# A third of the large one-hot rows of a graph build made on GpSimd, with VectorE's number rows moved to PSUM

## The chip, the cores and the metric

One core of one Trainium2 chip runs the program. The metric is device time in microseconds (us) of one execution, from the first to the last instruction with what lies around them. The engines are named as in the profile: PE is TensorE (PEld its weight loads), DVE is VectorE, ACT is ScalarE, POOL is GpSimd, SP is SyncE, whose queue issues the large transfers.

## The reference

Four graph networks run one after the other on 3125 nodes with 128 features and 103,125 edges, sorted by their target node. Each ends in a residual sum and a layer norm:

```python
x = _layernorm(x + _L0_gnn_ref(x, edge_index, ...))                # sum over neighbours, two products
x = _layernorm(x + _L1_gnn_ref(x, src, dst, ...))                  # two rounds of mean over neighbours
x = _layernorm(x + _L2_gnn_ref(x, edge_index, edge_weight, ...))   # four rounds of weighted sums, tanh
x = _layernorm(x + _L3_gnn_ref(x, edge_index_t, edge_attr_6, ...)) # sum with edge attributes
```

Every one of the eight rounds needs, for each node, a sum over its neighbours: `segment_sum(x[src], dst)`, in L2 with a weight per edge.

## The kernel before

The 3125 nodes are 25 chunks of 125 (`NC`, `NP`). The kernel first builds, for each target chunk, dense matrices of edge counts and of edge weights against all sources, keeps them in DRAM (`count_mats`, `weight_mats`), and then does each round's neighbour sums as matrix products that read these matrices through a ring of four buffers. The change lies in the build; the rounds behind it (from about 247 us on) stay as they are.

**What the build does.** A target node has up to 64 slots, one per edge. For each slot a record holds the source node as two codes, `hi` (0 to 127) and `lo` (0 to 25), and two halves of the weight, with slots on the partitions after a turn through TensorE (`record_rows`, `record_columns`; the turned records are `hi_c`, `lo_c`, `w_c`). Two chunks, an odd and an even one, form a pair; their 2 x 63 node columns are `T` = 0 to 125. For each node the kernel makes a large one-hot row of 128 numbers from `hi` (`hot_hi`) and small ones of 26 numbers from `lo`, as they are and times the weight (`hot_lo`). Per node, TensorE multiplies the two (line 1720: four matmuls a node), which leaves the counts and weights of all sources in PSUM. ScalarE copies them to staging buffers (lines 1271 and 1272), and SP's queue writes these to DRAM.

**The loops.** There are 13 pairs (`PAIRS`), of which the first has its odd half only. VectorE works in three steps per pair (`STEP_AT` = 0, 42, 84, 126), each with its own buffers for the one-hots. A step is three instructions of `produce`: the small compare (line 799), the large compare (line 801), the multiply with the weights (line 805). Ahead of a step of the next pair it waits on `sums_ok` until TensorE has used the old contents of that step's buffers. TensorE and ScalarE work in units of 8 or 9 nodes (`UNIT_AT`, 15 units a pair: 0 to 7 for the even chunk, 8 to 14 for the odd one). A unit fills two PSUM banks, and there are three such pairs of banks (`SLOTS3`), so TensorE waits on `weights_out` until ScalarE has copied the unit three before. TensorE waits on `hots_ok` where a step begins. Between units, at 3, 5, 9, 11 and 13 (`LUMP_AT`), it also does ten matmuls for the neighbour sums of the first round (`sum_counts`, line 1693), which gather in PSUM bank 7 (`SUM_BANK`). Bank 6 is free in the build.

**What sets the order.** Every engine's order is written out by hand, and they wait for one another through semaphores only. GpSimd has little to do in the build: after the gathers of the records (line 573) and three rows of numbers (`iota_hi`, `iota_lo`, lines 576 to 580) it fills half of a staging buffer with zeros (line 608, `blank_ok`), for which TensorE waits ahead of its first sum (line 1726), and then waits for the last sum. All engines first read `mode`, which picks the fast path (`by_mode`, line 398).

Of the kernel before, what the change touches and what calls it, by code (L numbers as in the profile page):

```python
# [23 lines left out]
F16 = mybir.dt.float16  # L24
# [3 lines left out]
ALU = mybir.AluOpType  # L28
# [5 lines left out]
D = 128  # L34
NP = 125
NC = NODES // NP
SLOTS = 64
PAIRS = (NC + 1) // 2
# [9 lines left out]
LO = NC + 1  # L48
UNITS = 15
SLOTS3 = 3  # L50
TPC = (NP + 1) // 2
# [3 lines left out]
UNITS_TO = tuple(1 + max(u for u in range(UNITS) if UNIT_AT[u] < a) for a in STEP_AT[1:])  # L55
STEPS = len(STEP_AT) - 1
SUM_BANK = 7
LUMP_AT = (3, 5, 9, 11, 13)
LAST_BANK = 0
GRP = 4  # L60
# [42 lines left out]
def build_program(nc, x, edge_pairs, edge_w, dst_blocks, edge_feats, w, out):  # L103

    ctx = ExitStack()
    with ctx:
        def sb(name, shape, dt=F32):
            return ctx.enter_context(nc.sbuf_tensor(name, shape, dt))

        def sem(name):  # L110
            return ctx.enter_context(nc.semaphore(name))
# [140 lines left out]
        own_block = [at(112096 + 2048 * i, NP, [GRP, NP], F16) for i in range(2)]  # L252
        edge_part = sb("edge_part", [NP, (2 * GRP + 3) * D])
        edge_in = edge_part[:, :].rearrange("p (c f) -> p c f", f=D)
        EDGE_TERM = [edge_in[:, 0:4, :], edge_in[:, 4:8, :], at(104000, NP, [GRP, D]), at(141504, NP, [GRP, D]),
# [29 lines left out]
        def record_bank(b, n):  # L285

            return ps[:, b % 4, 0:n * TPC] if b < 12 else ps[:, 6, (b - 12) * TPC:(b - 12 + n) * TPC]

# [36 lines left out]
        dinv_in = sem("dinv_in")  # L325
        rows_in = sem("rows_in")
        wm_ok = sem("wm_ok")
        w1_ok = sem("w1_ok")
# [211 lines left out]
        def _(pool):  # L540
# [64 lines left out]
            def fast():  # L605

                pool.wait_ge(rec_ok, RECS)
                nc.gpsimd.memset(stg_c[0][:, 0], 0.0).then_inc(blank_ok, 1)
                pool.wait_ge(sums_ok, UNITS * PAIRS + SUMS_PAD)
                feats_v = edge_feats.rearrange("(a b) t -> a (b t)", b=SLOTS)  # L610
# [37 lines left out]
        def _(dve):  # L648
# [136 lines left out]
            def produce(q, u, first=0):  # L785
# [11 lines left out]
                if not first:  # L797
                    dve.wait_ge(sums_ok, UNITS * q + UNITS_TO[u] - UNITS + SUMS_PAD)
                v.tensor_tensor(eq.rearrange("p t (a j) -> p t a j", j=2), numbers(iota_lo, n, LO),
                                code(lo_c[:, bass.ds(q, 1), t0:t0 + n, :], LO), ALU.is_equal).then_inc(eq_ok, 1)  # L800
                v.tensor_tensor(hot_hi[u][:, e, :].rearrange("p t (a j) -> p t a j", j=2), numbers(iota_hi, n, 128),  # L801
                                code(hi_c[:, bass.ds(q, 1), t0:t0 + n, :], 128), ALU.is_equal)
                dve.wait_ge(eq_ok, STEPS * q + u + 1)
# [241 lines left out]
            def fast():  # L1045
                dve.wait_ge(iotas, 1)
                dve.wait_ge(col_ok, 4)
                dve.sem_inc(eq_ok, 1)
# [320 lines left out]
        def _(pe):  # L1369
# [307 lines left out]
            def fast():  # L1677
# [21 lines left out]
                def chunk(q, odd):  # L1699
                    counts = (stg_all[0:NP, bass.ds((q + 1) % 2, 1), 0:STG_C // 2].bitcast(F16)  # L1700
                              .rearrange("p a (j k t) -> p (a j) k t", j=2, k=NC))
                    for u in range(UNITS_OF[0], UNITS) if odd else range(0, UNITS_OF[0]):
                        if u == LUMP_AT[0]:
                            pe.wait_ge(counts_out, UNITS * q)
                        if u in LUMP_AT:
                            k0 = KCH * LUMP_AT.index(u)
                            sum_counts(q - 1, counts, range(k0, k0 + KCH))
                        if u == NO_UNITS + 1:
                            pe.wait_ge(col_ok, 12)
                        pe.wait_ge(weights_out, UNITS * q + u - SLOTS3 + 1 + OUT_PAD)  # L1710
                        bank = 2 * (u % SLOTS3)
                        for T in range(UNIT_AT[u], UNIT_AT[u + 1]):
                            step = sum(T >= a for a in STEP_AT) - 1
                            if T == STEP_AT[step] or T == TPC:
                                pe.wait_ge(hots_ok, STEPS * q + step + 1)
                            o, e = 2 * LO * (T - UNIT_AT[u]), T - STEP_AT[step]
                            for a, z in ((0, 2), (2, 3)):
# [135 lines left out]
```

## Time and profile before

| | |
|---|---|
| three runs | median 1078.72 us (1075.72 to 1081.35) |
| profiled execution | 1076.68 us, span 1074.9 us |
| busy in the span: PE | 1002.1 us (93%) |
| DVE | 521.0 us (48%) |
| ACT | 275.7 us (26%) |
| POOL | 90.0 us (8%) |
| mean granted TensorE clock | 0.993 |

Busy time is a mean over stages with different limits. The chain of work that ended last runs through TensorE for 87% of the span, mostly the rounds' products (lines 1591 and 1598); the build shows in it with line 1720 and line 1693 at 6% each. What a change in the build is worth has to be read from the build itself, by who waits for whom in it.

### The profile page before, as it was taken

What the parts mean: (1) busy time and instruction counts of PE and PEld (TensorE: products, weight loads), DVE (VectorE), ACT (ScalarE), POOL (GpSimd) and SP (SyncE); (2) the same over time, 40 slices, a digit from 0 to 9 for tenths busy, and PEclk for the clock granted to TensorE, in tenths of its full rate; (3) what the DMA queues carried; (4) which work ended last, traced back from release to release, by engine and by line L of the source; (5) the groups of instructions that cost most, each with busy time, mean ns of one, the idle gap of its engine ahead of it and who ended that gap; (6) DMA issues with size and microseconds to landing.
All of it is one profiled execution on the core that took longest, in us unless ns stands there. A gap on an engine that the chain in (4) does not pass through costs nothing.

```text
span 1074.9 us, 24651 instructions
## 1 busy us (share of the span) xinstructions
PE 1002.1 (93%) x10246; PEld 596.3 (55%) x10246; DVE 521.0 (48%) x1025; ACT 275.7 (26%) x561; POOL 90.0 (8%) x108
## 2 busy tenths in 40 slices
PE   0479999999999999999999999999999999999997
PEld 0367777777546556444465444564445644447454
DVE  7899999975422344211242332242233434345434
ACT  0889999995200000100000000000000001112100
POOL 4610000002131200000000000000000000000100
PEclk9999999999999999999999999999999999999999
DMA  8338778879898847887669786598765997745951
GB/s 254 83 100 342 322 323 345 328 323 375 259 363 338 319 183 287 334 330 265 233 244 418 284 312 244 194 409 335 299 243 207 355 387 267 300 154 210 417 207 34
DMA packets 60044, 301.61 MB, mean 281 GB/s; under 512 B 10634, under 2 KB 14620, under 8 KB 56413
## 3 DMA queue, kind: packets, MB, share of 16 engines
q1 hardware_dynamic: 56650, 291.26, 70.7%
q0 software_dynamic: 3344, 9.67, 2.8%
q8 instruction: 32, 0.52, 0.2%
q14 instruction: 18, 0.15, 0.0%
HBM read 238.05 MB, written 62.87 MB: 280 GB/s over the span
## 4 chain that ended last, share of the span: by engine, by line
PE 87%; DVE 3%; issue 3%; ACT 3%; POOL 1%; DMA 1%; ACTq 0%; DVEq 0%; SPq 0%
PE ps L1598 49%; PE ps L1591 19%; PE ps L1693 6%; PE ps L1720 6%; PE ps L1510 2%; PE ps L1554 2%; PE ps L1541 2%; POOL arena L573 1%; ACT arena L1272 1%; ACT arena L1271 1%; DVE arena L805 1%; DMA edge_table<-arena 1%; DMA arena<-in_edge_w 0%; PE ps L1449 0%; DVE arena L801 0%
## 5 line engine op out<-in xcount | busy, mean ns | idle before, releaser
L1598 PE MATMUL ps<-arena 125*128 125x500 f32 (+2 forms) x700 | 267.8, 537 | 0.0
L1598 PE MATMUL ps<-arena,parts_even 125*128 125x500 f32 (+2 forms) x700 | 267.5, 537 | 0.0
L1598 PEld LDWEIGHTS ps<-arena,parts_even 125*128 125x128 f32 x700 | 130.5, 188 | 125.8 <-issue 111.3
L1598 PEld LDWEIGHTS ps<-arena 125*128 125x128 f32 x700 | 130.3, 188 | 124.9 <-issue 110.4
L965 DVE TENSOR_TENSOR arena<-ps,arena 128x500 f32<-128x500 f32 (+2 forms) x28 | 17.4, 623 | 296.9 <-PE ps L1598 296.9
L1356 ACT ACTIVATE arena<-arena,bcol 128x500 f32<-128x500 f32 (+2 forms) x28 | 18.7, 667 | 482.4 <-DVE arena L968 482.4
L1591 PE MATMUL ps<-arena 125*128 125x500 f16 (+3 forms) x700 | 137.7, 352 | 1.0 <-DVE arena L965 0.9
L1271 ACT ACTIVATE arena<-ps 128x450 f16<-128x450 f32 (+1 forms) x187 | 116.2, 621 | 9.9 <-PE ps L1720 9.9
L1720 PE MATMUL ps<-arena 64*128 64x52 f16 (+1 forms) x6300 | 97.3, 176 | 18.5 <-ACT arena L1272 14.4
L801 DVE TENSOR_TENSOR arena<-arena 128x5376 f16<-128x5376 f16 (+1 forms) x38 | 110.8, 2914 | 0.0
L1272 ACT ACTIVATE arena<-ps 128x450 f32<-128x450 f32 (+1 forms) x187 | 109.5, 586 | 0.0
L1720 PEld LDWEIGHTS ps<-arena 64*128 64x128 f16 x6300 | 86.8, 93 | 35.9 <-ACT arena L1272 17.6
L1591 PEld LDWEIGHTS ps<-arena 125*128 125x128 f16 (+1 forms) x700 | 66.9, 96 | 66.9 <-issue 1.4
L1693 PE MATMUL ps<-arena,parts_even 125*128 x630 | 78.9, 270 | 0.9 <-issue 0.9
L613 POOL DMA_INDIRECT arena<-in_edge_feats,ptr x25 | 23.7, 948 | 660.4 <-DVE S L1026 472.6
L1591 PE MATMUL ps<-arena,parts_even 125*128 125x500 f16 (+3 forms) x350 | 69.3, 352 | 0.0
L1693 PEld LDWEIGHTS ps<-arena,parts_even 125*128 125x128 f16 x630 | 55.6, 96 | 8.9 <-issue 1.2
L1361 ACT ACTIVATE std<-mv,eps_col 125x4 f32<-125x4 f32 (+2 forms) x21 | 6.2, 297 | 194.3 <-DVE mv L817 194.3
L1591 PEld LDWEIGHTS ps<-arena,parts_even 125*128 125x128 f16 (+1 forms) x350 | 33.5, 96 | 31.7 <-issue 0.5
L805 DVE TENSOR_TENSOR arena<-arena 128x2184 f16<-128x2184 f16 (+1 forms) x38 | 48.4, 1273 | 0.0
L1401 PE MATMUL ps<-ident,arena 125*128 125x63 f16 x200 | 9.1, 219 | 32.8 <-DVEq L731 32.8
L880 DVE TENSOR_TENSOR arena<-ps,brow 125x512 f32<-125x512 f32 (+2 forms) x14 | 8.9, 634 | 46.3 <-PE ps L1510 46.3
(190 smaller groups left out, 731.9 us busy)
## 6 DMA issues: line engine op xcount, KB each, us to landing
arena<-weight_mats SPq DMA_DIRECT2D x20, 3250.0 KB, 11.6
arena<-weight_mats SPq DMA_DIRECT2D x20, 3000.0 KB, 10.1
arena<-count_mats SPq DMA_DIRECT2D x15, 3125.0 KB, 17.6
weight_mats<-arena SPq DMA_DIRECT2D x25, 1562.5 KB, 8.0
count_mats<-arena SPq DMA_DIRECT2D x25, 781.2 KB, 3.9
arena<-weight_mats SPq DMA_DIRECT2D x4, 2437.5 KB, 8.7
arena<-weight_mats SPq DMA_DIRECT2D x4, 2250.0 KB, 8.2
arena<-count_mats SPq DMA_DIRECT2D x3, 2343.8 KB, 13.0
```

The costliest lines, as they stand in the source:

```text
L613: nc.gpsimd.indirect_dma_start(attrs[c % 3].rearrange("p s t -> p (s t)"), None, feats_v, bass.IndirectOffsetOnAxis(ptr8[:, c:c + 1], 1)). ...
L801: v.tensor_tensor(hot_hi[u][:, e, :].rearrange("p t (a j) -> p t a j", j=2), numbers(iota_hi, n, 128), code(hi_c[:, bass.ds(q, 1), t0:t0 + ...
L805: v.tensor_tensor(hot_lo[u][:, 1:3, e, :].rearrange("p k t m -> p t k m"), eq.unsqueeze(2).to_broadcast([128, n, 2, LO]), both.unsqueeze(2 ...
L1271: s.activation(halves(stg_c), sums_of(u, 0), ACT.Copy).then_inc(counts_out, 1)
L1272: s.activation(halves(stg_w), sums_of(u, 1), ACT.Copy).then_inc(weights_out, 1)
L1510: ins = t.matmul(o, a, b[:, :], start=(i == 0 and not (general and r == 7)), stop=(i == len(terms) - 1), skip_group_check=(general and r = ...
L1541: t.matmul(ps[:, 4 + q % 2, 0:z - a], WT["L2_W"][:, :], XT[:, a:z], start=True, stop=True).then_inc(s2_done, 1)
L1554: ins = t.matmul(ps[0:NP, 2 + q % 2, c * D:c * D + D], XT[:, k:k + NP], WT["L2_Wphi"][:, :], start=True, stop=True)
L1591: ins = t.matmul(o, lhs, rhs, start=(not loop and k == 0 and j == 0), stop=(not loop and k == NC - 1 and j == 1))
L1598: ins = t.matmul(o, xs[:, k, :], rhs, start=(k == 0), stop=(k == NC - 1))
L1693: ins = t.matmul(o, parts_even[:, j, k, :], counts[:, :, k, :], start=(k == 0 and j == 0), stop=(k == NC - 1 and j == 1), skip_group_check ...
L1720: ins = t.matmul(ps[:, bank + j, o + (LO if a else 0):o + 2 * LO], hot_hi[step][rows, e, :], hot_lo[step][rows, a:z, e, :], start=(T == UN ...
```

## The change

GpSimd makes the large one-hot rows of the last 14 nodes of every step of 42 (`KEEP` = 28), with one instruction per node: it compares the row `iota_hi` with one number per partition. [...] VectorE's large compare covers the first 28 nodes of a step; its small compare and its multiply stay whole. VectorE reads both number rows from PSUM bank 6, to which it copies them at the start of the fast path; it waits for ScalarE's last copy of x out of that bank first (`xt0_ok`). The last record columns, which were in bank 6, move to bank 7, and TensorE therefore waits for all 16 of them (12 before), ahead of its first neighbour sums. TensorE waits for GpSimd's one-hots (`pool_hots_ok`) at node 28 of each step.

```diff
+KEEP = 28
...
-        edge_part = sb("edge_part", [NP, (2 * GRP + 3) * D])
+        edge_part = sb("edge_part", [128, (2 * GRP + 3) * D])
+        pool_codes = edge_part[:, 0:PAIRS * STEPS * (STEP_AT[1] - KEEP)].rearrange("p (q s e) -> p q s e", s=STEPS, e=STEP_AT[1] - KEEP)
...
-            return ps[:, b % 4, 0:n * TPC] if b < 12 else ps[:, 6, (b - 12) * TPC:(b - 12 + n) * TPC]
+            return ps[:, b % 4, 0:n * TPC] if b < 12 else ps[:, SUM_BANK, (b - 12) * TPC:(b - 12 + n) * TPC]
+
+        hi_numbers = ps[:, 6, 384:448].bitcast(F16)
+        lo_numbers = ps[:, 6, 448:448 + LO // 2].bitcast(F16)
...
             def fast():
 
+                def take_codes(u, a, z):
+
+                    nc.gpsimd.tensor_copy(pool_codes[:, a:z, u, :], hi_c[:, a:z, STEP_AT[u] + KEEP:STEP_AT[u + 1], 0]).then_inc(codes_ok, 1)
+
+                def hots(q, u, first):
+
+                    if not first:
+                        pool.wait_ge(sums_ok, UNITS * q + UNITS_TO[u] - UNITS + SUMS_PAD)
+                    for e in range(KEEP, STEP_AT[u + 1] - STEP_AT[u]):
+                        ins = nc.gpsimd.tensor_scalar(hot_hi[u][:, e, :], iota_hi,
+                                                      pool_codes[:, q, u, e - KEEP:e - KEEP + 1],
+                                                      None, ALU.is_equal)
+                    ins.then_inc(pool_hots_ok, 1)
+
+                pool.sem_inc(pool_hots_ok, 1)
+                pool.wait_ge(col_ok, 4)
+                for u in range(STEPS):
+                    take_codes(u, 0 if u else 1, 4)
+                pool.wait_ge(codes_ok, STEPS)
+                hots(0, 1, True)
                 pool.wait_ge(rec_ok, RECS)
                 nc.gpsimd.memset(stg_c[0][:, 0], 0.0).then_inc(blank_ok, 1)
+                hots(0, 2, True)
+                pool.wait_ge(col_ok, 16)
+                for u in range(STEPS):
+                    take_codes(u, 4, PAIRS)
+                pool.wait_ge(codes_ok, 2 * STEPS)
+                for q in range(1, PAIRS):
+                    for u in range(STEPS):
+                        hots(q, u, False)
                 pool.wait_ge(sums_ok, UNITS * PAIRS + SUMS_PAD)
...
+                m = min(n, KEEP - (t0 - STEP_AT[u]))
-                v.tensor_tensor(eq.rearrange("p t (a j) -> p t a j", j=2), numbers(iota_lo, n, LO),
+                v.tensor_tensor(eq.rearrange("p t (a j) -> p t a j", j=2), numbers(lo_numbers, n, LO),
                                 code(lo_c[:, bass.ds(q, 1), t0:t0 + n, :], LO), ALU.is_equal).then_inc(eq_ok, 1)
-                v.tensor_tensor(hot_hi[u][:, e, :].rearrange("p t (a j) -> p t a j", j=2), numbers(iota_hi, n, 128),
-                                code(hi_c[:, bass.ds(q, 1), t0:t0 + n, :], 128), ALU.is_equal)
+                v.tensor_tensor(hot_hi[u][:, e.start:e.start + m, :].rearrange("p t (a j) -> p t a j", j=2),
+                                numbers(hi_numbers, m, 128),
+                                code(hi_c[:, bass.ds(q, 1), t0:t0 + m, :], 128), ALU.is_equal)
...
             def fast():
                 dve.wait_ge(iotas, 1)
+                dve.wait_ge(xt0_ok, GROUPS)
+                v.tensor_copy(ps[:, 6, 384:448], at(116200, 128, [64]))
+                link(v.tensor_copy(ps[:, 6, 448:448 + LO // 2], at(116456, 128, [LO // 2])))
                 dve.wait_ge(col_ok, 4)
...
+                        if u == NO_UNITS + 1:
+                            pe.wait_ge(col_ok, 16)
                         if u in LUMP_AT:
                             k0 = KCH * LUMP_AT.index(u)
                             sum_counts(q - 1, counts, range(k0, k0 + KCH))
-                        if u == NO_UNITS + 1:
-                            pe.wait_ge(col_ok, 12)
...
+                            if T == STEP_AT[step] + KEEP:
+                                pe.wait_ge(pool_hots_ok, STEPS * q + step + 1)
```

On GpSimd, where the fast path begins, the kernel before has the number rows (lines 576 to 580), the reading of `mode` (401, 402), the blank fill (608) and then the gathers that wait for the end of the build (613):

```order
L576 IOTA arena 125x64
L578 IOTA arena 128x128
L580 IOTA arena 128x26
L401 TENSOR_LOAD mode
L401 ISA x2
L402 COMPARE_AND_BRANCH
L608 MEMSET arena 128x3125
L613 DMA arena<-in_edge_feats,ptr 128x512 x3
```

After the change the same place reads as follows; 616 is a copy of codes, 623 a one-hot row of one node, 635 the blank fill, 648 the gathers:

```order
L408 COMPARE_AND_BRANCH
L616 CAST edge_part<-arena 128x3x14
L616 CAST edge_part<-arena 128x4x14 x2
L623 TENSOR_SCALAR arena<-arena,edge_part 128x128 x14
L635 MEMSET arena 128x3125
L623 TENSOR_SCALAR arena<-arena,edge_part 128x128 x14
L616 CAST edge_part<-arena 128x9x14 x3
L623 TENSOR_SCALAR arena<-arena,edge_part 128x128 x504
L648 DMA arena<-in_edge_feats,ptr 128x512 x3
```

Three copies and 14 one-hot rows now stand ahead of the blank fill, and 518 rows and three more copies between it and the gathers.

On VectorE, at the start of its fast path, the kernel before goes from the degrees (line 778) and `mode` straight to the first compares of the build:

```order
L778 TENSOR_SCALAR degr<-S 125x25
L401 TENSOR_LOAD mode
L401 ISA x2
L402 COMPARE_AND_BRANCH
L799 TENSOR_TENSOR arena<-arena 128x546
L801 TENSOR_TENSOR arena<-arena 128x2688
```

After the change, with the waits named, two copies to PSUM (`ps`) stand ahead of the compares, which read `ps` (835 is the small compare, 837 the large one, 842 the multiply):

```order
L1085 COPY ps<-arena 128x64 [waits xt0_ok,iotas]
L1086 COPY ps<-arena 128x13
L835 TENSOR_TENSOR arena<-ps,arena 128x546 [waits dve_chain,col_ok]
L837 TENSOR_TENSOR arena<-ps,arena 128x896
L842 TENSOR_TENSOR arena<-arena 128x21x2x26 [waits eq_ok]
L835 TENSOR_TENSOR arena<-ps,arena 128x1092
L837 TENSOR_TENSOR arena<-ps,arena 128x3584
L842 TENSOR_TENSOR arena<-arena 128x42x2x26 [waits eq_ok]
```

The large compare of the first, half step went from 2688 columns to 896, that of a whole step from 5376 to 3584; the small compare (546 and 1092 columns) and the multiply kept their sizes.

## Rows read from the trace of the kernel before

The rows are in the order in which the prediction comes to them. The arena is one large SBUF buffer in which most tiles lie, `ps` is PSUM.

**Rows 1.** Stretches: microseconds and instructions busy of each engine, clock, DMA share, GB/s.
```profile
140.00:160.00 20.00, 17.95 (x804) 15.41 (x800) 19.67 (x14) 19.05 (x43) 0.00 (x0) 1.00 0.80 328
```

**Rows 2.** Waits in the build, 60 to 250 us: total, times, longest.
```profile
PE ps L1720 <- ACT arena L1272: 14.4, 36, 0.6
...
DVE arena L799 <- PE ps L1720: 2.6, 8, 0.3
PE ps L1720 <- DVE arena L805: 2.2, 2, 1.8
```

**Rows 3.** Timeline of VectorE, one pair: start, duration, instruction, idle time before.
```profile
149.52 0.73 DVE L799 TENSOR_TENSOR arena<-arena 128x1092 f16<-128x1092 f16 x1 [0.33 <-PE ps L1720]
150.17 2.95 DVE L801 TENSOR_TENSOR arena<-arena 128x5376 f16<-128x5376 f16 x1
153.03 1.29 DVE L805 TENSOR_TENSOR arena<-arena 128x2184 f16<-128x2184 f16 x1
154.24 0.72 DVE L799 TENSOR_TENSOR arena<-arena 128x1092 f16<-128x1092 f16 x1
...
164.08 0.73 DVE L799 TENSOR_TENSOR arena<-arena 128x1092 f16<-128x1092 f16 x1 [0.33 <-PE ps L1720]
```

**Rows 4.** Timeline of TensorE, the beat of the build.
```profile
77.73 0.62 PE L1720 MATMUL ps<-arena 64*128 64x52 f16 x36 [0.40 <-DVE arena L805]
...
79.48 1.07 PE L1720 MATMUL ps<-arena 64*128 64x52 f16 x72
...
92.30 0.62 PE L1720 MATMUL ps<-arena 64*128 64x52 f16 x36 [0.40 <-ACT arena L1272]
...
237.85 0.62 PE L1720 MATMUL ps<-arena 64*128 64x52 f16 x36 [0.39 <-ACT arena L1272]
```

**Rows 5.** Groups of VectorE by form: busy and mean, idle time before.
```profile
L880 DVE TENSOR_TENSOR arena<-ps,brow 125x512 f32<-125x512 f32 x10 | 6.9, 692 | 38.3 <-PE ps L1510 38.3
...
L838 DVE TENSOR_TENSOR parts_even<-arena,parts_even 125x512 f16<-125x512 f32 x5 | 3.5, 693 | 0.2
```

**Rows 6.** Timeline of VectorE behind the build, beside GpSimd.
```profile
265.94 1.54 DVE L1018 TENSOR_TENSOR arena<-x_buf,arena 125x512 f16<-125x512 f32 x1
...
270.64 0.69 DVE L1018 TENSOR_TENSOR arena<-x_buf,arena 125x512 f16<-125x512 f32 x1
...
273.59 0.56 DVE L995 TENSOR_TENSOR arena<-ps,brow 125x384 f32<-125x384 f32 x1 [1.98 <-PE ps L1510]
```

**Rows 7.** Timeline of GpSimd, first 60 us.
```profile
2.27 0.29 POOL L561 TENSOR_SCALAR_AFFINE_SELECT ident<-ident 128x128 f32<-128x128 f32 x1 [0.17 <-POOL W L559]
...
49.11 0.25 POOL L578 IOTA arena<- 128x128 f16 x1
49.30 0.17 POOL L580 IOTA arena<- 128x26 f16 x1
55.36 2.70 POOL L608 MEMSET arena<- 128x3125 f16 x1 [5.88 <-DVE mode L781]
```

**Rows 8.** Groups of GpSimd by form, over the whole span.
```profile
L632 POOL TENSOR_TENSOR arena<-ident,own_more 125x250 f16<-125x250 f16 x2 | 1.2, 606 | 0.0
```

**Rows 9.** Timeline of GpSimd behind the build.
```profile
265.87 1.07 POOL L636 TENSOR_TENSOR arena<-arena 125x500 f16<-125x500 f16 x1 [16.05 <-DMA arena<-count_mats]
266.89 1.47 POOL L632 TENSOR_TENSOR arena<-ident,own_more 125x500 f16<-125x500 f16 x1
273.51 1.06 POOL L636 TENSOR_TENSOR arena<-arena 125x500 f16<-125x500 f16 x1 [5.15 <-DMA arena<-count_mats]
```

**Rows 10.** Timeline of TensorE, first sums and last sums.
```profile
59.26 0.62 PE L1720 MATMUL ps<-arena 64*128 64x52 f16 x36 [1.50 <-DVE arena L805]
...
63.56 0.46 PE L1720 MATMUL ps<-arena 64*128 64x52 f16 x24 [1.79 <-DVE arena L805]
...
243.95 1.07 PE L1720 MATMUL ps<-arena 64*128 64x52 f16 x72
```

**Rows 11.** Timeline of VectorE, first one-hots.
```profile
58.07 0.72 DVE L805 TENSOR_TENSOR arena<-arena 128x1092 f16<-128x1092 f16 x1
```

More of the change, by code:

```diff
@@ L252, in build_program @@
         own_block = [at(112096 + 2048 * i, NP, [GRP, NP], F16) for i in range(2)]
-        edge_part = sb("edge_part", [NP, (2 * GRP + 3) * D])
-        edge_in = edge_part[:, :].rearrange("p (c f) -> p c f", f=D)
+        edge_part = sb("edge_part", [128, (2 * GRP + 3) * D])
+        pool_codes = edge_part[:, 0:PAIRS * STEPS * (STEP_AT[1] - KEEP)].rearrange("p (q s e) -> p q s e", s=STEPS, e=STEP_AT[1] - KEEP)
+        edge_in = edge_part[0:NP, :].rearrange("p (c f) -> p c f", f=D)
         EDGE_TERM = [edge_in[:, 0:4, :], edge_in[:, 4:8, :], at(104000, NP, [GRP, D]), at(141504, NP, [GRP, D]),
@@ L326, in build_program @@
         rows_in = sem("rows_in")
+        codes_ok = sem("codes_ok")
+        pool_hots_ok = sem("pool_hots_ok")
         wm_ok = sem("wm_ok")
```

## The prediction

> **What bounds the kernel now.** The change touches one stage, the build of the adjacency matrices, in which the span runs from about 59 to 245 us; I read that stage alone, first by engine, then by who waits for whom, then one period of it instruction by instruction. In a 20 us stretch [rows 1] VectorE is busy for 19.67, ScalarE for 19.05 and TensorE for 17.95 us: three engines look like the bound at once, so busy time decides nothing. The waits do [rows 2]: over the whole build TensorE waits 14.4 us for ScalarE's copies out of PSUM and 2.2 us, twice only, for VectorE's one-hots, while VectorE waits 8 times for TensorE to give back a one-hot buffer. The engine that would be relieved is therefore not late: it runs ahead until its three buffers are full. One period shows why [rows 3]: the three VectorE instructions of a step start 0.65, 2.86 and 1.21 us apart, 4.72 us a step, 14.16 a pair of chunks; but the next pair begins 14.56 us after the last, after a 0.33 us wait for TensorE. TensorE's own beat [rows 4] is 14.57 us from 77.73 to 92.30, with the wait put down to VectorE in the first row and to ScalarE in the next, and (237.85 - 92.30) / 10 = 14.56 from there on. It is set by TensorE and ScalarE handing three pairs of PSUM banks to and fro, and it held already in the period whose first row still names VectorE. So I expect nothing from VectorE's relief after 77.73; what is open is the start, and whether the new division of work keeps up.
>
> **The steady part, edit by edit.** GpSimd takes 14 of the 42 large one-hots of a step, one instruction each. VectorE's large compare shrinks from 5376 to 3584 columns. The old one spends 2.86 us on 5376 [rows 3], 0.53 ns a column. At that rate the new one takes 1.92 us, the step 0.65 + 1.92 + 1.21 = 3.78, the pair 11.3 of 14.56 us. Whether it keeps that rate with the number row in PSUM no row of before shows, since VectorE reads only 4-byte numbers from PSUM there. What is shown is that PSUM itself costs nothing at the single rate: 512 columns of 4 bytes take 692 ns with one operand in PSUM and 693 with both in SBUF [rows 5]; 384 with one in PSUM take 0.56 us [rows 6], a slope of 1.03 ns and a start cost of 0.16 us, of which 0.09 overlaps the next start (2.95 against 2.86 in rows 3). So the price lies between 3.78 us a step and, at the single rate, 1.20 + 3.76 + 1.21 = 6.17. I take 3.78, because in the rows the double rate goes with 16-bit operands, which the code keeps, and the operand's place alone changed nothing. The Trainium skill speaks against the change here: VectorE: DVE Perf Modes, section "The perf-mode tier table", lists a two-tensor operation with any operand in PSUM at the single rate, by which the step would be the 6.17; its section "Why PSUM operands drop a tier" allows the double rate for 16-bit data. No run here decides it yet; the first reading is rival two below.
>
> GpSimd's new instruction (128 columns in and out, compared with one number per partition) isn't in the trace either. Below it: its blank fill writes 3125 columns in 2.70 us [rows 7], 0.86 ns each, so 0.11 us for 128 with no start cost at all. Nearest: writing 128 numbers of 16 bits, with the next start 0.19 us later [rows 7]. Above it: two operands of 250 columns take 606 ns [rows 8] and of 500 start 1.02 us apart [rows 9], a slope of about 1.7 ns, so 0.39 us for 128 columns of two operands. I take 0.21, just above the nearest row, for the one operand read.
>
> The engines hinder each other, and the rows say when. VectorE's subtraction of two SBUF operands takes 0.69 us alone and 1.54 when it starts inside a GpSimd instruction; it ends 0.54 us after that one does, and the next GpSimd instruction then takes 1.47 us against 1.07. An addition with one operand in PSUM runs through a GpSimd instruction at 0.56 us [rows 6, 9]. So the two compares should run beside GpSimd, and the multiply of two SBUF operands should shut it out for 1.21 us a step, while VectorE waits for at most the GpSimd instruction under way, 0.21 us. A GpSimd step is then 14 x 0.21 + 1.21 = 4.15 us against 14.56 / 3 = 4.85, and a VectorE step 3.78 + 0.21 = 3.99. Both hide behind the beat; if not, see rival one. TensorE gets three further waits a pair. An old one of the kind, at node 84, stands inside the 72 matmuls at 79.48, and these take 1.07 us, as the 72 without one do [rows 4, 10]: no charge. SP's and ScalarE's queues are not touched.
>
> **The start, where the sum is made.** Before, GpSimd reaches the fast path at 55.36 and fills the blank half of a staging buffer until 58.06 [rows 7]; the first one-hots are done at 58.07 + 0.72 = 58.79 [rows 11], the first sum starts at 59.26 [rows 10]. The edit puts the copies of the codes and the first 14 one-hots ahead of that fill, and TensorE waits for the fill. Three small copies at some 0.15 us, 0.45, and one semaphore of its own, 0.17 [rows 7], start the one-hots at 55.98; 14 x 0.21 = 2.94 and one small multiply of VectorE, 0.72, end them at 59.6; the fill ends at 62.3. With about 0.4 us for the release (0.47 in rows 10 and 11) TensorE starts at 62.7, 3.4 later. It gets 1.79 back, the wait at 63.56 [rows 10], because VectorE's first steps have a head start then: its copies of the number rows into PSUM cost half a microsecond before its first compare, but its second step still ends before TensorE asks. GpSimd's second batch is due when TensorE is at node 112, some 6 us after its start, and takes 4.15. The first period lasted 77.73 - 59.26 = 18.47; without the 1.79 it is 16.68, and the beat begins at 62.7 + 16.68 = 79.4, **1.7 us later**. The bounds: 0.15 us an instruction, no contention and 0.1 for release give 55.98 + 2.1 + 2.7 + 0.1 + 16.68 = 77.6, 0.1 earlier; 0.26 us and a release of 1.2 us give 80.9, 3.2 later. TensorE's wait for the last code columns moves from 12 to all 16 records; it starts after these now. Nothing behind the build hangs on when VectorE or GpSimd finish, only on the last sum (245.02, [rows 10]).
>
> The profiled execution takes 1076.68 us (span 1074.9), so 1078.4 after; the median of the runs shown is 2.0 higher, so I forecast **1080.4**, from 1078.6 to 1081.9 by the bounds of the start.
>
> **Rival one: GpSimd becomes the bound.** Its chain is 38 batches: 55.98 + 38 x 14 t + 37 x 1.21 + 0.72 + 2.7 for the fill + 0.8 for the second copies of the codes, and TensorE needs about 1.6 us for the nodes behind the last batch. That is 106.6 + 532 t, and passes the forecast's end of 246.7 from t = 0.263 us. At 0.31 the build ends at 271.5, 26.5 late: 1105 on the median. At 0.39 it is 69 late, 1148. For it: the threshold lies inside my bounds. Against: the nearest row is at 0.19.
>
> **Rival two: the number rows in PSUM cost VectorE its double rate.** Then 58.8 + 37 steps x 6.17 = 287.1, and 4.85 for TensorE's last third: 291.9 against 245.02, 46.9 late, **1126**. For it: no 16-bit row from PSUM in the trace. Against: nothing in the 4-byte rows that depends on PSUM.
>
> **Rival three: VectorE did set the beat.** The first row of rows 4 names it for a 0.40 us wait. If its fullness delayed ScalarE unseen, the beat could fall to what ScalarE is busy, 14.56 x 19.05 / 20 = 13.87, over 11 beats 7.6 us less: 1080.4 - 7.6 = 1073. Against: VectorE waits for TensorE eight times [rows 2] while the beat stays the same.
>
> **How the numbers follow.** Forecast 0.61, rival one 0.21, two 0.13, three 0.05. Within 0.5% (5.4 us, about what a measurement can tell here) lies the forecast: 0.61; slower is rivals one and two, 0.34; faster rival three, 0.05. The range: from 1076 (the lower bound less the spread of runs) to 1105 (rival one up to 0.31 us, 0.17 of its 0.21); left out are rival two, the rest of one and about half of three, 0.20.
>
> **What would show it.** Right: the beat still 14.56 us with TensorE waiting for ScalarE; VectorE idle some 3 us a pair, each time until TensorE releases a buffer; the large compare near 2.0 us; GpSimd's one-hots 0.26 us apart or less, with a gap at each multiply; the first sum near 62.7. Wrong: a large compare near 3.9 us (rival two), TensorE waiting for GpSimd beyond the first period (rival one), or a beat under 14.4 us (rival three).

## The result, and the profile after

The kernel after takes 1232.33 us (median, 1231.94 to 1233.07) against 1079.33 for the kernel before: ratio 1.1428, interval [1.1403, 1.1453]. The forecast was 1080.4, its range ended at 1105. What happened is **rival one**, at a price outside the bounds of its working: GpSimd has become the bound of the build.

The page of the kernel after, cut to what answers to the table of before: busy times, two of the rows of 40 slices, the chain that ended last, and the groups of GpSimd's one-hots (line 623) and VectorE's large compare (837):

```profile
span 1230.2 us, 25194 instructions
...
PE 1061.4 (86%) x10246; PEld 629.8 (51%) x10246; DVE 486.3 (40%) x1027; ACT 278.5 (23%) x561; POOL 430.7 (35%) x646
...
POOL 4699999999999212110000000000000000000110
PEclk9867777677777999999999999999999999999999
...
PE 66%; POOL 30%; DVE 2%; DMA 1%; issue 1%; ACT 0%; SPq 0%; POOLq 0%; ACTq 0%; DVEq 0%
...
L623 POOL TENSOR_SCALAR arena<-arena,edge_part 128x128 f16<-128x128 f16 x532 | 339.6, 657 | 0.2
...
L837 DVE TENSOR_TENSOR arena<-ps,arena 128x3584 f16<-128x3584 f16 (+1 forms) x38 | 75.2, 1978 | 0.0
```

GpSimd is at work in every slice from the third to the thirteenth, and now has 30% of the chain. Ahead of its 532 one-hot rows it stood idle for 0.2 us in all: it waited for nobody, its rows are the longest line of work in the build. The large compare, at 2.0 us, is what the prediction gave it.

Who waits for whom, 60 to 400 us (total, times, longest), against [rows 2]:

```profile
DVE arena L835 <- PE ps L1762: 178.5, 35, 9.2
ACT arena L1311 <- PE ps L1762: 161.7, 75, 9.4
...
PE ps L1762 <- POOL arena L623: 91.7, 35, 4.8
...
PE ps L1762 <- POOL arena L635: 10.6, 1, 10.6
PE ps L1762 <- ACT arena L1312: 10.4, 29, 0.6
```

TensorE waits for GpSimd 35 times in 38 steps, and VectorE and ScalarE in turn for TensorE. GpSimd at the start of the build (635 is the blank fill; the second to fourth line are three single rows out of the batch of the first):

```profile
57.23 10.18 POOL L623 TENSOR_SCALAR arena<-arena,edge_part 128x128 f16<-128x128 f16 x14
...
59.85 0.60 POOL L623 TENSOR_SCALAR arena<-arena,edge_part 128x128 f16<-128x128 f16 x1
...
61.58 0.60 POOL L623 TENSOR_SCALAR arena<-arena,edge_part 128x128 f16<-128x128 f16 x1
62.15 1.48 POOL L623 TENSOR_SCALAR arena<-arena,edge_part 128x128 f16<-128x128 f16 x1
...
67.35 2.70 POOL L635 MEMSET arena<- 128x3125 f16 x1
70.03 8.11 POOL L623 TENSOR_SCALAR arena<-arena,edge_part 128x128 f16<-128x128 f16 x14
```

The batch at 70.03 gives the price of a row: 8.11 / 14 = **0.58 us**, where the prediction took 0.21 and bounded it by 0.39. VectorE beside it:

```profile
59.95 2.01 DVE L837 TENSOR_TENSOR arena<-ps,arena 128x3584 f16<-128x3584 f16 x1
61.88 1.28 DVE L842 TENSOR_TENSOR arena<-arena 128x2184 f16<-128x2184 f16 x1
...
75.14 0.73 DVE L835 TENSOR_TENSOR arena<-ps,arena 128x1092 f16<-128x1092 f16 x1 [8.20 <-PE ps L1762]
75.79 2.02 DVE L837 TENSOR_TENSOR arena<-ps,arena 128x3584 f16<-128x3584 f16 x1
```

Both compares (75.14, 75.79) ran inside that batch of 8.11 us without making its rows longer. The GpSimd row at 59.85 began just ahead of a large compare and took 0.60. The multiply at 61.88 began inside the row at 61.58, which still took 0.60; the next row took 1.48 instead of 0.58. So the multiply holds GpSimd up and the compares don't, as argued, but by about 0.9 us, less than the multiply's 1.21, as the row under way goes on.

TensorE at the first sum, in the second period, and in the last step (1733 is the neighbour sums):

```profile
70.60 0.81 PE L1762 MATMUL ps<-arena 64*128 64x52 f16 x36 [10.65 <-POOL arena L635]
71.35 2.27 PE L1733 MATMUL ps<-arena,parts_even 125*128 x10
...
89.08 1.02 PE L1762 MATMUL ps<-arena 64*128 64x52 f16 x48 [4.77 <-POOL arena L623]
...
401.09 0.87 PE L1762 MATMUL ps<-arena 64*128 64x52 f16 x56 [0.58 <-POOL arena L623]
```

The first sum comes at 70.60 instead of 59.26 [rows 10], and the last ones end at 401.96 instead of 245.02: 156.9 us more, against 155.3 of the span (1230.2 - 1074.9). All of the loss lies in the build. The build from first to last sum, as one stretch, in the kernel before and then after (busy time of PE, PEld, DVE, ACT, POOL, the granted clock, DMA share, GB/s):

```profile
59.26:245.02 185.76, 167.83 (x6930) 142.50 (x6930) 174.87 (x112) 175.83 (x389) 0.00 (x0) 1.00 0.76 308
```

```profile
70.60:401.96 331.36, 227.18 (x6930) 175.88 (x6930) 135.78 (x106) 177.19 (x384) 330.34 (x521) 0.72 0.42 174
```

GpSimd is busy for 330.34 of 331.36 us. TensorE's matmuls, the same 6930, are busy for 59 us more: its granted clock is 0.72 on average, a mixture of 2.4 and 1.2 GHz, after it was 1.00 throughout. That is a consequence, and costs next to nothing here: GpSimd stood idle for 0.2 us, so no slower TensorE delayed it.

### The profile page after: what moved, and what is told of

The parts are those of the page before. It is cut to its first block, busy times and chain, and to the rows that moved or that the text cites. A ratio compares the mean times of both kernels' runs of the same rounds, so it can differ in the third digit from the quotient of the medians.

```text
span 1230.2 us, 25194 instructions
## 1 busy us (share of the span) xinstructions
PE 1061.4 (86%) x10246; PEld 629.8 (51%) x10246; DVE 486.3 (40%) x1027; ACT 278.5 (23%) x561; POOL 430.7 (35%) x646
## 4 chain that ended last, share of the span: by engine, by line
PE 66%; POOL 30%; DVE 2%; DMA 1%; issue 1%; ACT 0%; SPq 0%; POOLq 0%; ACTq 0%; DVEq 0%
PE ps L1638 43%; POOL arena L623 28%; PE ps L1631 16%; PE ps L1550 2%; PE ps L1594 2%; PE ps L1581 2%; POOL arena L580 2%; DMA edge_table<-arena 0%; DMA arena<-in_edge_w 0%; DMA arena<-edge_table,ptr 0%; PE ps L1489 0%; PE ps L1606 0%; PE ps L1573 0%; POOL arena L635 0%; ACT x_buf L1368 0%
## 5 line engine op out<-in xcount | busy, mean ns | idle before, releaser
L623 POOL TENSOR_SCALAR arena<-arena,edge_part 128x128 f16<-128x128 f16 x532 | 339.6, 657 | 0.2
L1762 PE MATMUL ps<-arena 64*128 64x52 f16 (+1 forms) x6300 | 117.6, 187 | 114.8 <-POOL arena L623 92.3
L1762 PEld LDWEIGHTS ps<-arena 64*128 64x128 f16 x6300 | 102.8, 100 | 142.6 <-POOL arena L623 96.0
L1733 PE MATMUL ps<-arena,parts_even 125*128 x630 | 117.5, 356 | 0.0
L1312 ACT ACTIVATE arena<-ps 128x450 f32<-128x450 f32 (+1 forms) x187 | 106.5, 570 | 0.0
L835 DVE TENSOR_TENSOR arena<-ps,arena 128x1092 f16<-128x1092 f16 (+1 forms) x38 | 27.3, 719 | 178.7 <-PE ps L1762 178.5
L1733 PEld LDWEIGHTS ps<-arena,parts_even 125*128 125x128 f16 x630 | 73.1, 124 | 23.6
L837 DVE TENSOR_TENSOR arena<-ps,arena 128x3584 f16<-128x3584 f16 (+1 forms) x38 | 75.2, 1978 | 0.0
L677 POOL TENSOR_TENSOR arena<-arena,ident 125x500 f16<-125x500 f16 (+2 forms) x7 | 6.8, 965 | 147.1 <-DMA arena<-count_mats 147.1
L671 POOL TENSOR_TENSOR arena<-arena 125x500 f16<-125x500 f16 (+2 forms) x14 | 13.7, 980 | 112.6 <-DMA arena<-count_mats 112.6
```

Source lines behind the costliest of these rows:

```text
L623: ins = nc.gpsimd.tensor_scalar(hot_hi[u][:, e, :], iota_hi, pool_codes[:, q, u, e - KEEP:e - KEEP + 1], None, ALU.is_equal)
L837: v.tensor_tensor(hot_hi[u][:, e.start:e.start + m, :].rearrange("p t (a j) -> p t a j", j=2), numbers(hi_numbers, m, 128), code(hi_c[:, b ...
L1312: s.activation(halves(stg_w), sums_of(u, 1), ACT.Copy).then_inc(weights_out, 1)
L1733: ins = t.matmul(o, parts_even[:, j, k, :], counts[:, :, k, :], start=(k == 0 and j == 0), stop=(k == NC - 1 and j == 1), skip_group_check ...
L1762: ins = t.matmul(ps[:, bank + j, o + (LO if a else 0):o + 2 * LO], hot_hi[step][rows, e, :], hot_lo[step][rows, a:z, e, :], start=(T == UN ...
```

## The experiments

`relief`, `psum_only` and `fill_first` were executed ten times each, every other run once. Over all executions on record the kernel before lies between 1073.65 and 1082.24 us, so a time of a single execution says nothing about a difference of a few us; there the rows decide.

**What is VectorE's relief worth by itself?** In `relief` GpSimd makes no one-hot rows and nobody waits for them; their places in the buffers stay blank.

```diff
-                hots(0, 1, True)
...
-                        hots(q, u, False)
...
+            for t_ in hot_hi:
+                nc.gpsimd.memset(t_[:, KEEP:, :], 0.0)
...
-                            if T == STEP_AT[step] + KEEP:
-                                pe.wait_ge(pool_hots_ok, STEPS * q + step + 1)
```

> VectorE is relieved of 14 nodes a step and nobody makes them: their large one-hot rows stay blank, GpSimd has no work in the build and TensorE does not wait for it. Theory (TensorE and ScalarE set the beat of 14.56 us a pair, VectorE runs ahead): the beat stays 14.56 us, only the 1.8 us wait in the first pair can go, so 1 to 2 us faster than the kernel before at most, and not slower by over 1 us. Rival (VectorE did set the beat): the beat falls to about 13.9 us, 6 to 9 us faster than before. VectorE's large compare should take 2.0 us as in the changed kernel.

Measured: 1080.41 against 1079.17, ratio 1.0019 [1.0005, 1.0034]. TensorE's timeline, then its waits from 60 to 250 us:

```profile
61.66 1.24 PE L1722 MATMUL ps<-arena,parts_even 125*128 x10 [1.09 <-ACT arena L1229]
...
79.50 0.39 PE L1722 MATMUL ps<-arena,parts_even 125*128 x1 [4.22 <-issue]
...
97.11 0.62 PE L1749 MATMUL ps<-arena 64*128 64x52 f16 x36 [0.39 <-ACT arena L1301]
...
242.59 0.62 PE L1749 MATMUL ps<-arena 64*128 64x52 f16 x36 [0.39 <-ACT arena L1301]
...
248.70 1.07 PE L1749 MATMUL ps<-arena 64*128 64x52 f16 x72
```

```profile
DVE arena L824 <- PE ps L1749: 37.2, 23, 6.8
```

A third of VectorE's large compare is gone, and the beat is (242.59 - 97.11) / 10 = 14.55 us, as in [rows 4]. VectorE spends what it saves waiting for TensorE, 37.2 us in place of 2.6. Without VectorE's fullness there is no faster beat: rival three is out. The 1.79 us of the first period are won, but the build still ends at 249.77, 4.75 later than before (the profiled executions differ by 3.7 us in span, the medians by 1.2, just over the 1 us that was allowed for): TensorE now waits 1.09 us for the record columns, and stands still for 4.22 us at a place where the profile names no releaser ("issue"). That second stall nobody had expected, and it is followed below.

In `psum_only` VectorE does all 42 nodes again, with its number rows in PSUM.

```diff
-KEEP = 28
+KEEP = 42
```

> VectorE makes all 42 nodes of a step, with its number rows in PSUM; GpSimd makes none. Theory (the place of the number row costs nothing for 16-bit operands; GpSimd alone made the changed kernel slow): large compare 2.9 to 3.0 us, time within 2 us of the kernel before, at most 1 us later because of the two copies at the start. Rival (rows in PSUM or the moved record columns cost part of the loss): large compare well over 3.1 us or a later first sum, over 5 us slower.

Measured: 1081.61 against 1079.17, 1.0018 [1.0003, 1.0032]. VectorE's group of the large compare, by form:

```profile
L808 DVE TENSOR_TENSOR arena<-ps,arena 128x5376 f16<-128x5376 f16 x37 | 109.1, 2949 | 0.0
```

2949 ns for 5376 columns with an operand in PSUM, 2.95 us with both in SBUF [rows 3]: the place in PSUM costs this 16-bit compare nothing, and rival two is out. The Trainium skill, VectorE: DVE Perf Modes, has both readings: "The perf-mode tier table" would have it at the single rate, and "Why PSUM operands drop a tier" lets 16-bit data keep the double one. The runs agree with the second. The kernel as a whole is slightly slower, about as much as `relief`: its median is 2.4 us higher where 2 were allowed for, and TensorE has the stall without a releaser here too, 4.07 us long, though GpSimd makes no rows there and VectorE makes all of them.

**Is it GpSimd's share that sets the time?** `keep34` gives GpSimd 8 nodes a step, `keep36` gives it 6.

```diff
-KEEP = 28
+KEEP = 34
```

> GpSimd makes 8 nodes a step in place of 14. Theory (only GpSimd's chain counts: 38 batches at 0.58 us a row, plus about 0.8 us for each multiply of VectorE): the build ends near 57.2 + 38 x 8 x 0.58 + 37 x 0.8 + 5.3 = 268 us, so 23 us slower than the kernel before, against 155 in the changed kernel. Rival (the loss hangs on TensorE's added waits or its lower granted clock, which 8 nodes bring as well as 14): more than 80 us slower.

Measured: 1099.21 against 1079.17. The build ends at 267.24. The chain of rival one, with the price and the charge measured in the kernel after (0.58 a row and 0.85 a multiply, below), gives 55.98 + 304 x 0.58 + 37 x 0.85 + 5.8 = 269.6, where 5.8 is the sum of that chain's other terms (0.72, 2.7, 0.8 and 1.6). Waits of TensorE from 60 to 270 us:

```profile
PE ps L1762 <- ACT arena L1312: 11.6, 27, 0.6
...
PE ps L1762 <- POOL arena L623: 10.5, 8, 1.6
```

Up to 130 us the beat is still 14.55, since GpSimd has some head start; then GpSimd sets it. The seven pairs whose first sums lie from 146.13 to 260.07 take 5.43 us a step on average, against 8 x 0.58 + 0.85 = 5.49.

```diff
-KEEP = 28
+KEEP = 36
```

> GpSimd makes 6 nodes a step. A batch is then 6 x 0.58 + about 0.8 for VectorE's multiply = 4.3 us, under the 4.85 us of a third of the beat. Theory (GpSimd costs nothing until its batch passes the beat): beat 14.56 us again, build 3 to 6 us late by the start alone, 1078 to 1083 us. Rival (a cost that goes with the number of GpSimd's rows, whatever the beat): between the 20 us of 8 nodes and none, some 15 us slower.

Measured: 1083.61 against 1082.24. Waits from 60 to 260 us, then TensorE's timeline:

```profile
POOL arena L623 <- PE ps L1762: 39.1, 33, 2.7
```

```profile
62.93 0.81 PE L1762 MATMUL ps<-arena 64*128 64x52 f16 x36 [5.07 <-POOL arena L635]
...
81.21 0.39 PE L1733 MATMUL ps<-arena,parts_even 125*128 x1 [3.27 <-issue]
230.24 0.62 PE L1762 MATMUL ps<-arena 64*128 64x52 f16 x36 [0.39 <-ACT arena L1312]
...
244.78 0.62 PE L1762 MATMUL ps<-arena 64*128 64x52 f16 x36 [0.39 <-ACT arena L1312]
```

Now GpSimd waits for TensorE, 33 times, and the beat is 14.54. The border lies between 6 and 8 nodes: 6 x 0.58 + 0.85 = 4.3 us a step is under the 4.85 that the beat leaves, the 5.5 of 8 nodes over it. What is left is the start: the first sum waits for the blank fill, 3.7 us later than in [rows 10], and the stall without a releaser is there again, 3.27 us at 81.21.

**Does the fill's place cost that?** `fill_first` has 6 nodes, too, with the fill where it was before.

```diff
+                pool.wait_ge(rec_ok, RECS)
+                nc.gpsimd.memset(stg_c[0][:, 0], 0.0).then_inc(blank_ok, 1)
...
                 for u in range(STEPS):
                     take_codes(u, 0 if u else 1, 4)
                 pool.wait_ge(codes_ok, STEPS)
                 hots(0, 1, True)
-                pool.wait_ge(rec_ok, RECS)
-                nc.gpsimd.memset(stg_c[0][:, 0], 0.0).then_inc(blank_ok, 1)
```

> 6 nodes a step on GpSimd as in the run before, but GpSimd fills the blank half ahead of its copies and one-hots, as in the kernel before. Theory (the fill's place cost the first sum 3 us): first sum near 60 us in place of 62.9, beat 14.56 us, 1079 to 1082 us, that is within 3 us of the kernel before, since TensorE's stall of some 3 to 4 us in the first pair takes back what VectorE's head start gives. Rival (with the fill out of the way the head start counts): 3 us or more faster than the kernel before.

Measured: 1079.94 against 1078.21, 1.0014 [0.9997, 1.0031]. TensorE's timeline:

```profile
60.08 0.62 PE L1762 MATMUL ps<-arena 64*128 64x52 f16 x36 [1.40 <-PEq L1723]
...
78.95 0.39 PE L1733 MATMUL ps<-arena,parts_even 125*128 x1 [2.62 <-issue]
```

The first sum is 2.85 us earlier than in `keep36`. Yet nothing is won over the kernel before: in the profiled executions the build ends at 249.84, 4.8 us later, with the stall once more. This is the best division found, and it is worth no measurable time.

**What does a GpSimd row pay for?** Four edits keep 14 instructions a step and change what each does. `half_width` compares 64 columns instead of 128, and the other 64 stay blank:

```diff
-                        ins = nc.gpsimd.tensor_scalar(hot_hi[u][:, e, :], iota_hi,
+                        ins = nc.gpsimd.tensor_scalar(hot_hi[u][:, e, 0:64], iota_hi[:, 0:64],
...
+            for t_ in hot_hi:
+                nc.gpsimd.memset(t_[:, KEEP:, :], 0.0)
```

> GpSimd makes 14 nodes a step as in the changed kernel, but only 64 of the 128 columns of each row; the others stay blank. Theory one (the 0.58 us go by the column): 0.32 to 0.35 us a row, build ends near 270 us, about 25 us slower than the kernel before. Theory two (a fixed charge per instruction): still 0.55 to 0.58 us a row and about 150 us slower.

Measured: 1149.81 against 1079.17, GpSimd's first rows:

```profile
56.76 1.29 POOL L623 TENSOR_SCALAR arena<-arena,edge_part 128x64 f16<-128x64 f16 x3
```

0.43 us a row instead of 0.58: half the columns take off a quarter, which neither of the two theories had. There is both a price a column and a fixed one. The build ends at 317.92; the chain of rival one gives 55.98 + 532 x 0.42 + 37 x 0.85 + 5.8 = 316.7 at 0.42 a row, and 322.0 at 0.43.

`constant` compares with a fixed number instead of the one per partition, which is the node's code as a 4-byte number in `pool_codes`:

```diff
-                                                      pool_codes[:, q, u, e - KEEP:e - KEEP + 1],
+                                                      5.0,
```

> As the changed kernel, but GpSimd compares its number row with the constant 5 in place of the node's code, so the one-hots of its 14 nodes a step are of no use. The rows of the run before gave 0.58 us for 128 columns and 0.42 for 64: 2.6 ns a column and 0.25 us an instruction. Theory one (the 0.25 us are the reading of the number per partition): 0.35 to 0.40 us a row, some 80 to 115 us faster than the changed kernel. Theory two (any one-operand instruction costs as much): 0.55 to 0.60 us, no change.

Measured: 1236.67 against 1075.23. `f32_row` reads the row of numbers as 4-byte numbers, which GpSimd writes to `edge_part` ahead:

```diff
-                        ins = nc.gpsimd.tensor_scalar(hot_hi[u][:, e, :], iota_hi,
+                        ins = nc.gpsimd.tensor_scalar(hot_hi[u][:, e, :], edge_part[:, 1200:1328],
...
```

> As the changed kernel, with GpSimd's number row held as 4-byte numbers; the one-hots stay 16 bits wide. Theory one (turning 16-bit inputs into 4-byte numbers costs part of the 2.6 ns a column): under 0.50 us a row and over 40 us faster than the changed kernel. Theory two: 0.55 to 0.60 us and no change.

Measured: 1232.14 against 1075.23. `multiply_small` multiplies with a column of small numbers instead of comparing:

```diff
-                                                      pool_codes[:, q, u, e - KEEP:e - KEEP + 1],
-                                                      None, ALU.is_equal)
+                                                      eps_col[:, :],
+                                                      None, ALU.mult)
```

> As the changed kernel, but GpSimd multiplies its number row by a small number per partition (1e-5) in place of comparing it, so its 14 rows a step are of no use. Theory one (the compare is what takes 2.6 ns a column): 0.35 to 0.45 us a row, over 60 us faster than the changed kernel. Theory two (the width and form of the instruction, not its operation): 0.55 to 0.60 us, no change.

Measured: 1235.17 against 1082.24. GpSimd's group of line 623 in these three, in their order (busy, mean ns of one, idle before):

```profile
L623 POOL TENSOR_SCALAR arena<-arena 128x128 f16<-128x128 f16 x532 | 311.0, 585 | 33.8
```

```profile
L623 POOL TENSOR_SCALAR arena<-edge_part 128x128 f16<-128x128 f32 x532 | 340.4, 659 | 0.2
```

```profile
L623 POOL TENSOR_SCALAR arena<-arena,eps_col 128x128 f16<-128x128 f16 x532 | 341.1, 669 | 0.2
```

With the constant each row shows a little shorter, but a gap follows it (311.0 + 33.8 = 344.8 us, against 339.8 of the kernel after). Neither the number per partition, nor the width of the input, nor the comparison is what costs.

`one_wide` makes one instruction of 1792 columns out of the 14, with a constant:

```diff
-                    for e in range(KEEP, STEP_AT[u + 1] - STEP_AT[u]):
-                        ins = nc.gpsimd.tensor_scalar(hot_hi[u][:, e, :], iota_hi,
-                                                      pool_codes[:, q, u, e - KEEP:e - KEEP + 1],
-                                                      None, ALU.is_equal)
+                    n = STEP_AT[u + 1] - STEP_AT[u] - KEEP
+                    ins = nc.gpsimd.tensor_scalar(hot_hi[u][:, KEEP:, :], iota_hi.unsqueeze(1).to_broadcast([128, n, 128]),
+                                                  5.0, None, ALU.is_equal)
```

> As the changed kernel, but GpSimd writes its 14 rows of a step with one instruction of 1792 columns that compares with the constant 5, so the rows are of no use; a constant cost as much as the code before. Theory one (2.6 ns a column and 0.25 us an instruction, as from 64 and 128 columns): 4.9 us a batch, build ends near 280 us, about 35 us slower than the kernel before. Theory two (the width hardly counts in long instructions, 0.9 ns a column as in the blank fill): under 2 us a batch, which hides behind the beat, within 8 us of the kernel before.

Measured: 1083.53 against 1082.24, a miss: the wide instruction was expected to leave the kernel some 35 us slower than before. GpSimd's timeline, then VectorE's:

```profile
69.40 4.72 POOL L623 TENSOR_SCALAR arena<-arena 128x1792 f16<-128x1792 f16 x1
...
74.20 4.72 POOL L623 TENSOR_SCALAR arena<-arena 128x1792 f16<-128x1792 f16 x1
79.00 4.72 POOL L623 TENSOR_SCALAR arena<-arena 128x1792 f16<-128x1792 f16 x1
```

```profile
71.18 2.79 DVE L841 TENSOR_TENSOR arena<-arena 128x2184 f16<-128x2184 f16 x1
...
76.46 2.31 DVE L841 TENSOR_TENSOR arena<-arena 128x2184 f16<-128x2184 f16 x1
```

The price a column held. (4.72 - 0.58) / (1792 - 128) = 2.5 ns a column, which leaves 0.26 us fixed, and 0.26 + 64 x 2.5 ns = 0.42 for 64 columns, where `half_width` had 0.43. What failed was the charge for the multiply. Here it is VectorE's multiply that waits: it takes 2.79 and 2.31 us instead of 1.29, while GpSimd's instruction isn't stretched at all: the one at 79.00, beside which no multiply runs, takes 4.72 us too. VectorE has that time to spare, and a step of 4.80 us (74.20 - 69.40) just fits under 4.85. So the 13 more fixed parts and the time lost to the multiply, 13 x 0.26 + 0.85 = 4.2 us a step, are the difference between hidden and 153 us late.

**Does the move of the number rows to PSUM do its work?** `sbuf_rows` is the kernel after with VectorE's number rows back in SBUF.

```diff
-                v.tensor_tensor(eq.rearrange("p t (a j) -> p t a j", j=2), numbers(lo_numbers, n, LO),
+                v.tensor_tensor(eq.rearrange("p t (a j) -> p t a j", j=2), numbers(iota_lo, n, LO),
...
-                                numbers(hi_numbers, m, 128),
+                                numbers(iota_hi, m, 128),
```

> As the changed kernel, but VectorE compares with number rows in SBUF, as the kernel before did. Theory (a VectorE instruction with two SBUF operands shuts GpSimd out, one with an operand in PSUM does not): the two compares, 0.64 and 1.94 us a step, now hold GpSimd up too, most of their time, so 37 x 1.5 to 2.6 = 55 to 95 us slower than the changed kernel, 1285 to 1330 us. Rival (the place of the number rows makes no difference to GpSimd): 1232 us.

Measured: 1311.45, 79 us above the kernel after. One GpSimd row, then VectorE beside it:

```profile
59.20 3.25 POOL L623 TENSOR_SCALAR arena<-arena,edge_part 128x128 f16<-128x128 f16 x1
```

```profile
58.75 2.10 DVE L837 TENSOR_TENSOR arena<-arena 128x3584 f16<-128x3584 f16 x1
60.78 1.28 DVE L842 TENSOR_TENSOR arena<-arena 128x2184 f16<-128x2184 f16 x1
```

One row of 0.6 us is stretched to 3.25: it began inside the first of these two instructions of VectorE, which read two operands from SBUF, and ends at 62.45, 0.39 us behind the end of the second. VectorE hardly notices. The change does what it says of PSUM: it lets both work at once, and that is worth 79 us in this division of the work.

**Whose is the stall without a name?** `before_again` is the kernel before, unchanged.

> The kernel before, unchanged, for a second profile. In the first one TensorE stands still for 0.92 us in the tenth matmul of a neighbour-sum block of the first pair, with nothing that the profile shows to wait for; in the two kernels without GpSimd's work it stood 4.2 and 4.1 us at that place. Theory one (the stall differs from execution to execution): another value between 0.5 and 5 us, with the span longer by the difference. Theory two (it belongs to the changed program): 0.9 us again.

Measured: 1076.18. TensorE at the place in question:

```profile
75.07 0.28 PE L1693 MATMUL ps<-arena,parts_even 125*128 x1 [0.81 <-issue]
```

0.81 us here and 0.92 in the first profile, against 4.22 in `relief`, 4.07 in `psum_only`, 3.27 in `keep36` and 2.62 in `fill_first`: the longer stall comes with the changed programs. In the kernel after, TensorE's only such wait in the build is 0.80 us, at 81.92. For these stalls the profile names no releaser, but its table of DMA packets has a trace of them. In `relief`, from 76 to 78 us, one packet lies on a queue of its own:

```profile
q8 instruction: 1, 0.02, 2.7%
```

It has 16 KB and lasts from 77.10 to 77.98 us, and TensorE goes on at 79.50, 1.52 us behind its end. In the other five runs named here, the two profiles of the kernel before among them, TensorE goes on 1.37 to 1.54 us behind the end of such a packet. So it seems to wait there for its own next instructions. In both profiles of the kernel before the packet starts 5.9 us after the one ahead of it on that queue, in the four changed programs 7.8 to 8.4 us after. Why it comes later there stays open, and no run took a suspected cause away.

## Why the prediction was wrong, by its own steps

- **The step that failed: the price of GpSimd's new instruction.** It was taken at 0.21 us, with 0.11 and 0.39 as bounds; it is 0.58, made of 0.26 fixed and 2.5 ns a column. The upper bound came from two-operand rows [rows 8, 9], at 1.7 ns a column, on the premise that reading one operand can't cost more than reading two. The runs show the reverse, and no variant of the operands or the operation changed it. The Trainium skill, GPSIMD Engine Reference, section 3.1 "Elementwise — side-by-side cycle accounting", points the same way as the premise: it puts the two-input form at about 2.6 cycles an element, which it calls the floor of reading two inputs, and the best case of a tight loop at about 1.8. Here the measured order is the other one, 2.5 ns a column for one operand and 1.7 for two.
- **Rival one was the right mechanism, its formula included.** 106.6 + 532 x 0.58 is 415; the build ended at 401.96. The difference is the charge for the multiply: 1.21 us a step was assumed. GpSimd's rows run from 57.23 to 401; taking off 532 x 8.11 / 14 = 308.2, the fill and the copies leaves some 31 us, 0.85 a step. 37 x (1.21 - 0.85) = 13 explains the difference. Its threshold of 0.263 us a row for 14 rows lies, at the true price, between 6 and 8 rows, and that is what `keep34` and `keep36` show. It was given a chance of 0.21 only, because the working bounded the price too low.
- **The bound of the build: right.** VectorE doesn't set the beat; `relief` leaves it at 14.55. The forecast's whole basis, that nothing is to be won from VectorE after the first period, is what leaves `fill_first`, where GpSimd holds nobody up in the beat, level with the kernel before.
- **PSUM at the double rate: right.** The compare of 3584 columns takes 2.01 us, and 1.93 between starts (61.88 - 59.95), against the 1.92 that were worked out (2.86 x 3584 / 5376 is 1.91).
- **Who shuts out whom: right in kind, sized too large.** The compares run beside GpSimd, the multiply doesn't; it costs GpSimd 0.85 us a step, not 1.21.
- **TensorE's three further waits, costed at nothing: no charge where GpSimd is early** (`keep36`: beat 14.54); in the kernel after they are where the 91.7 us fall.
- **The start: sized too small, mostly by the same price.** The first sum was put at 62.7 and came at 70.60. Of these 7.9 us, 14 x (0.58 - 0.21) = 5.2 are the price of the first 14 rows. Another 1.3 are VectorE's multiplies: three of them met the longer batch (58.68, 61.88, 65.65), and held it up for 10.18 - 8.12 = 2.06 us where one of 0.72 was counted. 1.25 come from the batch's start, at 57.23 instead of 55.98; of these 1.1 lie ahead of the change, as VectorE writes `mode` at 55.36 instead of 54.27. The rest is the release. With 6 nodes the first sum came at 62.93. The wait for the last record columns was costed at nothing; where the start isn't late (`relief`) it is 1.09 us. The 1.79 us were regained in `relief`, but the stall without a releaser took more than that.

## What to carry to other kernels

An operation that the trace doesn't hold has no upper bound from the rows of another form: if the sign of the result hangs on its price (here a threshold of 0.263 us inside the assumed range of 0.11 to 0.39), the price has to be measured before work is divided by it. Where work is handed to an idle engine in many small instructions, the fixed part counts as much as the columns: 128 columns cost 0.26 us fixed and 0.32 for the columns, and one instruction of 14 times the width hid where 14 didn't. And the relieved engine must be the one that is late: relief of an engine that already waits for others is worth nothing, while the new helper adds one more that can be late.

## What the runs showed of the hardware that was not expected

- GpSimd's one-operand compare is slower a column (2.5 ns, with 0.26 us fixed) than its two-operand instructions (1.7 ns, [rows 8, 9]).
- Which of the two engines loses was not the same for short and long instructions of GpSimd; nothing between these two lengths was run. Against rows of 0.6 us, VectorE's multiply kept its 1.28 us (at 61.88) and GpSimd lost about 0.9. Against an instruction of 4.72 us VectorE lost up to 1.5 us and GpSimd nothing. There the multiply ended at 73.97 and 78.77; if it ran for its usual 1.29 us at the end, it got going at 72.68 and 77.48, both 3.28 us after GpSimd's start (69.40 and 74.20) and so 1.44 us ahead of its end.
- Where TensorE waits for GpSimd again and again, its granted clock falls in between: in the build of the kernel after ten neighbour-sum matmuls took 2.27 us (71.35), soon after a wait of 10.65 us, with a granted clock of 0.50, the lower level of 1.2 GHz. Ten of them take 1.24 us in `relief` at 61.66, after a wait of 1.09, at 1.00, the level of 2.4 GHz.
